# Stage 2 of a graph block: denominators taken by token, q placed twice by DMA, and a group's squares contracted in one block

### Which function is being tuned?

```python
y = A * jnp.einsum('bhni,bhnj,bhije->bhne', qn, qn, kv_mod) + scale ** 2 * Bc * jnp.einsum('bhnd,bhde->bhne', qn, kv) + scale ** 4 * Cc * vsum
y_norm, y = (y[..., :1], y[..., 1:])
y = y / y_norm
out = jnp.transpose(y, (0, 2, 1, 3)).reshape(B, N, H * D)
return out @ Wproj.T + bproj
```

### Which lines change?

The denominators are summed for each token by four matmuls with four columns each, inverted as 125 x 16 values, spread along the row by a copy and turned by TensorE; before, a matmul spread the two parts of `w_t` over all rows, and 128 x 250 values were inverted twice a step. q is staged by a DMA and turned once, in full; four DMAs place it twice in `q_dup`, ScalarE rounds both copies, and VectorE subtracts in the lower half. The four chunks of a group's squares are contracted together, at fill 9 and at fill 2 of the next step. GpSimd's addition of `bproj` moves to VectorE, and several waits and list positions move, as shown in part:

```diff
@@ -81,13 +81,13 @@
                 d, i = divmod(ch * 128 + f, HD)
                 for part in range(2):
                     for x in {i, (i + d) % HD}:
-                        s[hp * 64 + part * HD + x, (hp * CH + ch) * 128 + f] = 1
+                        s[part * 64 + hp * HD + x, (hp * CH + ch) * 128 + f] = 1
     for b in range(H // 2):
         for hp in range(2):
...
@@ -695,13 +697,27 @@
...
                 def step(j, r, div):
+                    p = r % 2
                     if isinstance(j, int) and j == TILES // 2 - 2:
-                        sp.wait_ge(s_qst, TILES // 2)
+                        sp.wait_ge(s_qst[0], 16 * (TILES // 2 - TILES // 4))
+                        sp.wait_ge(s_qst[1], 16 * (TILES // 4))
                         load_first(sp)
-                    sp.wait_ge(s_x2, j)
-                    sp.dma_start(out_v[:, bass.ds(j * 2 - 2, 2), :], row[:, (r - 1) % 4, :, 0:D]
-                                 ).then_inc(s_out[(r - 1) % 4], 16)
-                run(sp, 1, TILES // 2 + 1, step)
+                    if inside(j + 2, TILES // 2):
+                        wait(sp, s_trf, j + 1)
+                        sp.dma_start(q_st[:, p, :].rearrange("p (t d) -> p t d", t=2),
+                                     q_all[:, bass.ds(j * 2 + 4, 2), :]).then_inc(s_qst[p], 16)
+                    if inside(j + 1, TILES // 2):
+                        sp.wait_ge(s_evf, j + 2)
+                        wait(sp, s_qlo, j + 1)
+                        for part in range(2):
+                            for b in range(2):
+                                sp.dma_start(q_dup[64 * part:64 * part + 64, bass.ds(b, G, 2), :],
+                                             q_fT[64 * b:64 * b + 64, 1 - p, :, :]).then_inc(s_qd, 16)
+                    if inside(j - 1, TILES // 2):
+                        sp.wait_ge(s_x2, j)
+                        sp.dma_start(out_v[:, bass.ds(j * 2 - 2, 2), :], row[:, (r - 1) % 4, :, 0:D]
+                                     ).then_inc(s_out[(r - 1) % 4], 16)
+                run(sp, -2, TILES // 2 + 1, step)
...
@@ -713,17 +729,10 @@
...
                 def step(j, r, div):
                     p = r % 2
-                    if inside(j, TILES // 2):
-                        if isinstance(j, int) and j == 0:
-                            pool.wait_ge(b_ld, LOADS)
-                        xj = x_all[:, bass.ds(j * 2, 2), :]
-                        pool.tensor_tensor(xj, xj, bproj_t[:].unsqueeze(1).to_broadcast([PT, 2, D]),
-                                           ALU.add).then_inc(s_xb, 1)
...
@@ -738,9 +747,6 @@
                         wait(pool, s_tmp, j)
                         pool.tensor_tensor(prod[:], rows[:, p, :, 0:D].rearrange("p t (h d) -> p t h d", h=GH),
                                            gp[:].unsqueeze(3).to_broadcast([PT, 2, GH, GD]), ALU.mult).then_inc(s_prod, 1)
-                        pool.wait_ge(s_wh, j + 1)
-                        wait(pool, s_yn[1], j)
-                        pool.tensor_tensor(w_lo[:], w_t[:], w_hi[:].bitcast(F32), ALU.subtract).then_inc(s_wl, 1)
...
@@ -849,9 +854,9 @@
...
-                        pe.wait_ge(s_evh, 2 * (j + 1))
+                        pe.wait_ge(s_qlo, j + 1)
...
@@ -873,45 +878,55 @@
                 def contract(g, j, c):
 
                     pe.wait_ge(s_sqd, j * FILLS + 9 * g + 4 * (c // 2) + 4)
-                    if c == 0:
-                        wait(pe, s_y[g], j)
+                    if c == 0 and g == 0:
+                        wait(pe, s_y[0], j)
                     for r in range(R):
                         q = slice(HD * r, HD * r + HD)
-                        pe.matmul(p_y[g][q, 0:NP], coef[:, g, c, q], sq[:, g, r, c, :], start=c == 0,
-                                  stop=False, skip_group_check=True)
+                        mm = pe.matmul(p_y[g][q, 0:NP], coef[:, g, c, q], sq[:, g, r, c, :], start=c == 0 and g == 0,
+                                       stop=g == 1 and c == CH - 1, skip_group_check=True)
+                    if g == 1 and c == CH - 1:
+                        mm.then_inc(s_yn[1], 1)
 
                 def finish(g, j, p):
 
                     pe.wait_ge(s_sqd, j * FILLS + 9)
-                    pe.matmul(p_y[g][:, 0:NP], coef5[:, g, :], sq5[:, p, :], start=False, stop=False,
+                    if g == 1:
+                        wait(pe, s_y[1], j)
+                    pe.matmul(p_y[g][:, 0:NP], coef5[:, g, :], sq5[:, p, :], start=g == 1, stop=False,
                               skip_group_check=True)
                     pe.matmul(p_y[g][:, 0:NP], lin[:, g, :], q_fT[:, p, g, :], start=False, stop=True,
-                              skip_group_check=True)
-
-                def spread_norm(g, j, p):
-
-                    pe.wait_ge(s_wl, j + 1)
-                    for i, w in enumerate((w_hi, w_lo)):
-                        mm = pe.matmul(p_y[g][:, NP:2 * NP], blk_r[:], w[:, g, :], start=i == 0, stop=i == 1,
-                                       skip_group_check=True)
-                    mm.then_inc(s_yn[g], 1)
-
-                def turn_hl(j, p, i):
-
-                    pe.wait_ge(s_qhi, j + 1)
-                    pe.wait_ge(s_qlo, j + 1)
-                    if i == 0:
-                        wait(pe, s_evx, j - 3)
-                    else:
-                        pe.wait_ge(s_evh, 2 * j + 1)
-                    for b in range(2):
+                              skip_group_check=True).then_inc(s_fin1 if g else s_yn[0], 1)
+
+                def sum_denominators(j):
+
+                    pe.wait_ge(s_w2, 2 * (j + 1))
+                    for u in range(2):
+                        for g in range(G):
+                            mm = pe.matmul(p_gram[0:PT, u * H + R * g:u * H + R * g + R],
+                                           w_t[:, g, u * PT:(u + 1) * PT], cst[:, C_M4:C_M4 + R], start=True, stop=True)
+                    mm.then_inc(s_dsum, 1)
+
+                def spread_reciprocals(j):
+
+                    pe.wait_ge(s_rdx, j + 1)
+                    wait(pe, s_gev, j - 2)
+                    pe.wait_ge(s_evf, min(j + 2, TILES // 2) if isinstance(j, int) else j + 2)
+                    for g in range(G):
                         for u in range(2):
-                            hh = 2 * (2 * i + b)
-                            mm = pe.transpose(
-                                p_tr[:, b * NP + u * PT:b * NP + (u + 1) * PT],
-                                q_hl[:, p, u * H + hh:u * H + hh + 2, :, :].rearrange("p h w d -> p (h w d)").bitcast(F32),
-                                ident[0:PT, 0:PT])
-                    mm.then_inc(s_trh, 1)
+                            mm = pe.transpose(p_tr[:, g * NP + u * PT:g * NP + (u + 1) * PT],
+                                              rdx[:, u, R * g:R * g + R, :].rearrange("p h d -> p (h d)"),
+                                              ident[0:PT, 0:PT])
+                    mm.then_inc(s_rdt, 1)
+
+                def turn_q(j, p, div):
+
+                    pe.wait_ge(s_qst[1 - p], 16 * (div(1, 2) + 1))
+                    wait(pe, s_evr, j)
+                    for g in range(G):
+                        for u in range(2):
+                            mm = pe.transpose(p_tr[:, g * NP + u * PT:g * NP + (u + 1) * PT],
+                                              q_st[:, 1 - p, u * D + g * 128:u * D + (g + 1) * 128], ident[0:PT, 0:PT])
+                    mm.then_inc(s_trf, 1)
...
@@ -931,72 +946,54 @@
                     for k in range(FILLS):
                         if main:
                             fill(j, p, k)
-                        if prev:
-                            if k == 0:
-                                finish(1, j - 1, 1 - p)
-                            if k == 2:
-                                contract(1, j - 1, 2)
-                                contract(1, j - 1, 3)
-                            if k == 3:
-                                spread_norm(1, j - 1, 1 - p)
-                            if k in (9, 10):
-                                project(j - 1, k // 10)
-                        if nxt:
-                            if k in (4, 7):
-                                turn_hl(j + 1, 1 - p, k // 7)
-                            if k == 11:
-                                pe.wait_ge(s_qst, j + 2)
-                                pe.wait_ge(s_evh, 2 * (j + 2))
-                                for g in range(G):
-                                    for u in range(2):
-                                        mm = pe.transpose(p_tr[:, g * NP + u * PT:g * NP + (u + 1) * PT],
-                                                          q_st[:, 1 - p, u * D + g * 128:u * D + (g + 1) * 128],
-                                                          ident[0:PT, 0:PT])
-                                mm.then_inc(s_trf, 1)
-                        if main:
-                            if k == 5:
```

(208 more changed lines are left out.)

41 lines of the change are left out of this document (6 added, 35 removed).

### What does the profiler show before the change?

One profiled execution on the slowest core, in us unless ns is written; L12 is line 12 of the kernel. 1 busy time (PEld: TensorE's weight loads), 2 busy tenths in 40 slices (PEclk: granted clock), 3 DMA queues, 4 the chain that ended last, 5 costly groups with the idle time before them and its releaser, 6 DMA issues. The chain is left out here.

```text
span 1279.7 us, 28454 instructions
## 1 busy us (share of the span) xinstructions
PE 1144.2 (89%) x9301; PEld 841.5 (66%) x9301; DVE 995.8 (78%) x1962; ACT 767.0 (60%) x1758; POOL 628.0 (49%) x606
## 2 busy tenths in 40 slices
PE   4999999999859998988899898863999999999993
PEld 2544444444437776766677676652999998998993
DVE  2999999999957987888888897763577777777663
ACT  3666666666437775655656665522666666666762
POOL 1465555555547666766767766541013232232133
PEclk8999999999969999999999998975999999999997
DMA  3222222221131111111111111312114223232200
GB/s 105 71 68 65 66 66 66 66 66 56 30 53 33 35 42 43 41 45 36 42 41 42 40 44 42 123 37 92 51 65 111 67 79 109 59 102 93 66 15 15
DMA packets 69563, 76.52 MB, mean 60 GB/s; under 512 B 29500, under 2 KB 58397, under 8 KB 69377
## 3 DMA queue, kind: packets, MB, share of 16 engines
q1 hardware_dynamic: 42116, 55.99, 14.8%
q0 software_dynamic: 26688, 18.77, 6.3%
q10 hardware_dynamic: 696, 0.95, 0.2%
HBM read 42.31 MB, written 35.90 MB: 61 GB/s over the span
## 5 line engine op out<-in xcount | busy, mean ns | idle before, releaser
L790 ACT ACTIVATE sq<-p_sel 128x500 f32<-128x500 f32 (+1 forms) x425 | 226.9, 578 | 95.7 <-PE p_sel L869 93.3
L1263 POOL DMA_INDIRECT out<-res,token x64 | 98.6, 1541 | 306.9 <-DVE res L1436 292.3
L239 DVE TENSOR_TENSOR feat<-kv 125x2048 f32<-125x2048 f32 x100 | 232.8, 2329 | 3.5 <-ACT kv L333 2.9
L869 PE MATMUL p_sel<-q_hlT,sel 128*128 128x250 f32 x800 | 178.7, 327 | 12.8 <-ACT sq L790 12.7
L1381 DVE TENSOR_TENSOR h_lo<-h,h_hi 128x492 fp32r<-128x492 f32 x128 | 84.9, 667 | 99.3 <-ACT h_hi L1289 98.8
L869 PEld LDWEIGHTS p_sel<-q_hlT,sel 128*128 128x128 f32 x800 | 124.8, 195 | 55.1 <-ACT sq L790 34.6
L1360 PE MATMUL p_o<-w_hi,h_hi 128*123 128x256 f32 x512 | 146.2, 286 | 1.1 <-DVE h_lo L1381 1.1
L1360 PE MATMUL p_o<-w_hi,h_lo 128*123 128x256 f32 x512 | 143.8, 281 | 0.0
L1360 PE MATMUL p_o<-w_lo,h_hi 128*123 128x256 f32 x512 | 143.7, 281 | 0.0
L1285 ACT ACTIVATE h<-p_h,b_now 128x492 f32<-128x492 f32 x128 | 85.1, 665 | 76.5 <-PE p_h L1337 66.7
L422 PE MATMUL p_acc<-feat,kv 125*32 125x512 f32 x800 | 109.6, 620 | 14.3 <-DVE feat L239 14.3
(11 more groups left out here) (191 smaller groups left out, 2684.7 us busy)
## 6 DMA issues: line engine op xcount, KB each, us to landing
q_all<-in_w SPq DMA_DIRECT2D x16, 1024.0 KB, 15.0
slots<-blank SPq DMA_DIRECT2D x24, 334.4 KB
slot_rows<-slots SPq DMA_DIRECT2D x16, 501.6 KB
table<-t_st SPq DMA_DIRECT2D x50, 127.0 KB
x_all<-in_x SPq DMA_DIRECT2D x50, 125.0 KB
out<-row SPq DMA_DIRECT2D x25, 250.0 KB
out<-res,token POOLq DMA_INDIRECT x64, 5.2
q_all<-in_b SPq DMA_DIRECT2D x1, 984.0 KB
```

The costliest lines, as they stand in the source:

```text
L239: return eng.tensor_tensor(feat[:, u, R * g:R * g + R, 0:NF].rearrange("p h (d i) -> p h d i", d=ND), view(k, 0, [[KVW, R], [0, ND], [1, H ...
L790: act.activation(o, p_sel[k % 3][:, 0:n], ACT.Square).then_inc(s_sqd, 1)
L869: mm = pe.matmul(bank[:, c * NP:(c + 1) * NP], sel[:, (head % 2) * CH + ch, :], q_hlT[:, p, head // 2, :], start=True, stop=True)
L1263: pool.indirect_dma_start(out, bass.IndirectOffsetOnAxis(ap=token[:, (2 * p + b - 2) % 4, i:i + 1], axis=0), res[:, b, i, :], None, bounds ...
```

### How long did it take before?

| what | value |
|---|---|
| time, median of 3 runs | 1279.06 us (1278.87 to 1281.21) |
| profiled execution, its own time / its span | 1281.49 us / 1279.7 us |
| 550 to 750 us, inside stage 2: matmuls busy | 181.4 us of 200 |
| the same: VectorE / ScalarE / GpSimd busy | 171.9 / 123.2 / 139.5 us |
| granted TensorE clock in its four parts of 50 us | 0.93, 0.93, 1.00, 0.97 |
| the same: weight loads waiting for ScalarE's squares | 16.6 us in 23 waits |
| the same: 84 transposes of q's two parts (L910), busy | 12.4 us |
| the same: 42 matmuls of the norm (L895), busy | 11.6 us |
| the same: 80 narrow gate matmuls (L1002), busy | 12.0 us |
| the same: VectorE's `gs` of 125x8 (L1097), mean | 1665 ns |

### Faster or slower?

New time over old: 1.0484, so slower.

The kernel became slower: 1342.71 us (1340.73 to 1344.75) against 1280.13 us, a ratio of 1.0484, 95% interval 1.0453 to 1.0514. The forecast was 1225 us, with a range of 1195 to 1256. The profiled spans are 1339.5 us after and 1279.7 us before.

A forecast was written before the change was run, and what follows sets the result against it. The prediction took TensorE to bound stage 2's step: 0.9 + 0.6 + 1.1 + 0.6 - 0.9 = 2.3 us a step, 57 us in 25, less 3 us for a longer start, gave 1225 us, range 1195 to 1256.

The forecast's parts named there:

- The strongest way to slower: Stage 2: q's new chain isn't done when TensorE starts the next step; 3.5 us a step missed, 1310 us; slower 0.08.
- 11 us of room: Slack forecast for q's staging DMA in a step, against some 2 us for its 512 runs of 1000 bytes.
- TensorE bounds it: Stage 2's step of about 19.3 us is set by TensorE, busy nine tenths, so savings there count 25 times.
- Contraction gives 0.9 us: TensorE in stage 2: two blocks of four chunks take 3.1 us a step instead of 4.1; gives 0.9 us.
- Other TensorE work gives 0.6 us: Stage 2: transposes and norm matmuls of about 1.6 us go, narrow matmuls and transposes of about 1.0 us come.
- The projection's wait gives 1.1 us: Stage 2: VectorE's two reciprocals ahead of y_t shrink to 16 columns, so the projection waits less; up to 1.1 us.
- Some of ScalarE's waits go: another 0.6 us: Stage 2: VectorE and GpSimd get lighter by over 2 us a step, so some ScalarE waits go; 0.6 us.
- Less 3 us for a longer start: Start of stage 2: a longer start takes 3 us off the 57 us gained in 25 steps.

### Why was the prediction wrong?

**The main cause of the loss is a chain through VectorE's list, not any operation's cost.** TensorE's first fill of a step needs q's subtraction. The change put that subtraction behind `row` (VectorE's addition that writes a step's finished rows), which waits until GpSimd's scatter has read its buffer, and it put the computation of that scatter's slots late in the same list. Between 600 and 800 us `row` waited 46.2 us for the scatter, and TensorE 22.5 us for the subtraction. With the subtraction alone moved ahead of `row` the kernel took 1291.75 us instead of 1342.71: 51 us of the 62.6 us lost (the kernel before had 1283.03 us beside the one and 1280.13 us beside the other; as ratios, 1.0068 instead of 1.0484). With that block of slots and `tmp` (the graph attention's sum) alone put back in their old places it took 1293.03 us. In the steady part the chain cost 2.8 us a step: 20.69 us, and 17.87 with the subtraction ahead of `row`.

**"The strongest way to slower"** named this place, q's chain that ends behind in-order work on VectorE, and priced a miss of 3.5 us a step, 1310 us, but the whole of slower had a chance of 0.08. The step that failed was to give q's chain "11 us of room" by counting the DMA's time alone, and so to take back only 0.9 us a step for it. The data did not use the room up: in the kernel after, ScalarE's second copy of q ended at 698.3 us, and the subtraction started only at 700.6, behind `row`, while TensorE had been through with the step's work at 699.2. The waits ahead of an instruction in its engine's list had to be followed, and `row`'s wait for the scatter was already in the trace of before, 11.6 us in 9 of 25 steps.

**"TensorE bounds it"** was too simple. With two of four gathers left out of GpSimd's list, and TensorE's work untouched, the kernel before went from 1282.20 to 1268.56 us. GpSimd's gathers, the scatter, its landing and `row` made a chain about as long as TensorE's stream. So work taken off TensorE could not count in full. How much of the 13.6 us is that chain and how much the granted clock, which rose along with it, is not shown. With the subtraction ahead of `row` the chain alone fills the step: 17.84 us from one `row` to the next.

**The clock.** This is part of the loss. TensorE had waited 2.3 us for the subtraction when it began its first fill at 680.85 us. The granted clock was still at 1.00 of full speed then, stood at 0.50 from 681.4 to about 684.8 us, and was back at 1.00 by 685.0, when TensorE had worked without a break since that fill. Columns: stretch, its length, PE, weight loads, VectorE, ScalarE, GpSimd busy, granted clock, DMA share, GB/s; kernel after:

```profile
680.80:682.20 1.40, 1.35 (x8) 1.36 (x9) 1.37 (x5) 0.59 (x1) 0.90 (x2) 0.71 0.32 96
682.20:684.40 2.20, 2.20 (x8) 1.71 (x6) 1.26 (x4) 1.06 (x2) 1.20 (x2) 0.50 0.28 99
```

That is the lower of the two levels, 1.2 GHz. The matmuls with `gram` in that place took 605 ns on average, against 374 in the kernel before. They took 374 again with slots and `tmp` put back, where the granted clock was 1.00 in three parts of 50 us and 0.97 in one. Their busy time was 16.3 us for 36 of them against 10.1 us for 40, so these four of a step alone cost some 0.8 us more. The Trainium skill, "TensorE: Matmul & The Clock Gate", section "What's actually happening", says that the clock is throttled by default and that activity releases it; the trace agrees: the clock fell after a wait and came back with uninterrupted work.

**"Contraction gives 0.9 us"**: a block of four chunks took 1.83 us, not 1.56, because its 32 weight loads hold the stream for 1.43 us and not for twice the 0.58 us of a block of two. Two blocks of four are 3.66 us, against 4.06 us for the three blocks of two and two single chunks before: 0.4 us.

**"Other TensorE work gives 0.6 us"**: some 0.3 us. The four narrow matmuls issue as eight with a full weight load each and took 0.95 us of weight loads, the four transposes 0.45 us, together 1.40 us. The removed transposes and norm matmuls had taken 0.91 and 0.76 us a step, 1.67 us. The sum of all weight loads did not fall, because the contraction's own had grown from 2.06 us a step (three times 0.58, twice 0.16) to 2.86 (twice 1.43): with two gathers left out of each kernel, they were busy 141.1 us in 200 at 18.38 us a step in the old form and 152.2 us at 17.48 us in the new with slots and `tmp` put back, 13.0 and 13.3 us a step.

**"The projection's wait gives 1.1 us"**: this came. The wait is 0.0 in the kernel after and with the subtraction ahead of `row`.

**"Some of ScalarE's waits go: another 0.6 us"**: nothing. Weight loads waited 16.6 us in 200 for ScalarE's squares before, and 18.4 us with the subtraction ahead of `row`.

Together, with the subtraction ahead of `row`, a step became 1.33 us shorter than before. The gain was real, but it was little more than half of the 2.3 us. TensorE's terms above add up to 1.8 us; the rest is lost because the scatter's chain then fills the step.

**"Less 3 us for a longer start"**: it was 15 us. The first fill began at 392.8 us against 377.8. (The prediction put stage 2 at 450 to 860 us, which is too late and too short; its sum goes by 25 steps and does not rest on that.) Kernel after, at the start of stage 2:

```profile
381.60 1.09 PE L927 MATMUL p_tr<-cst,q_st 125*128 125x125 f32 x4 [12.06 <-DMA q_st<-q_all]
...
390.25 1.13 ACT L829 ACTIVATE q_hlT<-q_dup 128x500 fp32r<-128x500 f32 x2 [5.56 <-DMA q_dup<-q_fT]
```

A copy of 0.63 us on VectorE had staged q; the DMA was issued at 372.9 us behind five loads and its data were there at 381.6. The second DMA cost some 4 us more, from its last issue at 386.0 us. Once in the pipeline this was hidden; at the start nothing hid it. The first three steps took 16.4 to 17.7 us in the kernel after, with the subtraction ahead of `row` and with slots and `tmp` put back alike, against 15.8 before; no run shows why.

**The end was not in the forecast at all.** Two steps before the last, SyncE issues the experts' first weights, and then q's four DMAs, which now stand behind them:

```profile
846.18 0.44 SPq L1170 DMA_DIRECT2D q_all<-in_w  x1
...
850.70 3.54 SPq L714 DMA_DIRECT2D q_dup<-q_fT  x4
...
875.52 0.62 ACT L829 ACTIVATE q_hlT<-q_dup 128x500 fp32r<-128x500 f32 x1 [11.51 <-DMA q_dup<-q_fT]
876.67 0.79 PE L874 MATMUL p_sel<-q_hlT,sel 128*128 128x250 f32 x2 [12.10 <-ACT sq L796]
```

TensorE waited 12.1 us there, once. Rows 21 to 24 took 63.7 us against 53.6. They took 60.9 us with slots and `tmp` put back and 63.7 with the subtraction ahead of `row`, where TensorE waited 10.0 and 17.6 us at this place, so the order of VectorE's list does not cause it. That q's DMAs landed late because the large loads stood ahead of them is read from the trace and not tested. The Trainium skill, "DMA: Bandwidth & Descriptors", section "Issuing engines are not separate DMA queues", says that all DMAs run on the same 16 engines and that another issuing engine saves only the time of issuing; no run here shows whether that holds for these four.

The start and the end are why the kernels with either order of VectorE's list still are not faster than before, though their steps are 1.33 and 0.88 us shorter. With the subtraction ahead of `row` (1291.75 us) the profiled span was 12.2 us longer than before: 21.2 us up to row 0, 2.7 us in rows 0 to 4, 10.2 us in rows 21 to 24 and 0.8 us at the end, less the 22.7 us that 17 steps gave back. With slots and `tmp` put back (1293.03 us) it was 9.5 us longer: 14.4 + 3.9 + 7.3 - 1.2 - 15.0. This says where the time lies; no run isolates the start or the end.

What stays open is which engine would set the step of the kernel before if GpSimd had still less to do: with two gathers out, VectorE (busy 183.3 us of 200) and TensorE's wait ahead of the projection (15.7 us in 200) both remain.

### What carries over to other kernels?

In a kernel of fixed in-order lists such as this one, moving an operation is a change of its own: before counting what a step saves, write down for the instruction that the critical engine needs next which waits stand ahead of it in its own engine's list, and follow each one round to the step before. A value that the next step's first instruction needs belongs ahead of anything that waits for a DMA. And where a copy is turned into a DMA, look at the two places where nothing may hide its latency, as here: the start, where the pipeline is empty, and any place where a large load is issued ahead of it. Price both apart from the steady step.

### What did the hardware show unexpectedly?

- VectorE and GpSimd held each other up on tiny operations. An addition of 125x8 values on VectorE that takes 0.16 us took 2.13 us (688.37 to 690.50), until GpSimd's addition ended at 690.47. This happened in 13 of the 25 steps after and delayed the slots there; none of these additions took so long with the subtraction ahead of `row`. In the kernel before, the same sat in `gs`: 3.49 us (672.14 to 675.63) until the second of two GpSimd additions had ended, and 0.17 us in the step before, hence the mean of 1665 ns. The other way round, GpSimd's `ve` of 125x2 values took 1.20 us beside VectorE's subtraction (700.60 to 701.80) and 0.19 us away from it. The Trainium skill, "SBUF — State Buffer", section "SBUF: two separate sides", says that the port pair shared by the two is locked for a whole instruction and that the loser waits. The trace agrees on when the waits end; VectorE's addition, though, was held from 0.8 us before the recorded start of GpSimd's, and no run shows by what.
- Between 600 and 800 us a scatter of 125 rows landed 3.7 to 4.2 us after its issue, and its issuing instruction held GpSimd for 1.27 us; with its wait in a chain this counts more than its bytes.
- After a stall of 2 to 3 us in each step TensorE ran some 3 us at half its clock, so a wait cost more than its own length.
